# Condition blocks of a routed feed-forward kernel: read from DRAM into block diagonals by DMA, in place of transposes and copies

## The edit

The gathered matrices are stored to a DRAM tensor `cond_sel`, and four DMAs, one for each place q on the diagonal, read them from there into `cond_diag`, in runs of D = 32 floats. All five are issued by ScalarE. The reorders, the eight transposes and the sixteen copies are gone. TensorE waits for the four DMAs ahead of the logit matmuls, where it used to wait for the copies ahead of the last `x_routed`; on ScalarE the issues stand before the last `xt_from_psum`. The semaphores of the old path are dropped, and `sel_out` and `diag_in` are new.

```diff
@@ -47,6 +47,7 @@
     wr_v = w_router.rearrange("(k p) e -> p k e", p=P)
     z_dram = nc.dram_tensor("z_dram", [TOK, H], F32, kind="Internal").ap()
     y_dram = nc.dram_tensor("y_dram", [PAIRS, H], F32, kind="Internal").ap()
+    cond_sel = nc.dram_tensor("cond_sel", [B, C * D], F32, kind="Internal").ap()
     z_view = z_dram.rearrange("(g p) h -> p g h", p=P)
     y_view = y_dram.rearrange("(c g p) h -> p c g h", p=P, c=2)
...
@@ -140,12 +141,9 @@
         gu_bank = [ps_a[:, 2 + n, 0:GU] for n in range(2)]
         ht_bank = [ps_b[0:IH, n, 0:KT * P] for n in range(2)]
         y_bank = [ps_b[:, 2 + n, 0:H] for n in range(2)]
-        M = D // Q
         xt_bank = [ps_b[:, n, :] for n in range(2 * KT)]
-        cond_t = ps_a[:, 3, :].rearrange("p (m b) -> p m b", m=M)
         free_bank = ps_b[:, 2, P:2 * P]
         cond_sb = z_rows[0:B, 4:8, :].rearrange("b n h -> b (n h)")
-        cond_dc = z_rows[0:B, 0:4, :].rearrange("b n h -> b (n h)").rearrange("b (d c) -> b d c", c=C)
         xr_wide = ps_a[:, :, :].rearrange("p k n -> p (k n)").rearrange("p (g r e) -> p g r e", g=G, e=E)
         logit_wide = ps_b[:, :, :].rearrange("p k n -> p (k n)").rearrange("p (g n) -> p g n", g=G)
         logits = bass.AP(ps_b, 0, [[4 * NT, P], [P + E, G], [1, E]])
...
@@ -235,17 +230,9 @@
             e0, k = split_piece(n)
             return d_stage[0:IH, k, e0:e0 + EH, :]
 
-        def columns_first(copy, half, *how):
-            ds = slice(half * D // 2, (half + 1) * D // 2)
-            return copy(cond_dc[:, ds, :], cond_sb[:, :].rearrange("b (c d) -> b d c", c=C)[:, ds, :], *how)
-
-        def diagonal_blocks(copy, rs, *how):
-            for q in range(Q):
-                for r in rs:
-                    src = cond_t[r * C:(r + 1) * C, :, :].rearrange("c m (g q) -> c q g m", q=Q)[:, q, :, :]
-                    dst = cond_diag[q * C:(q + 1) * C, :, q, :].rearrange("c g (m r) -> c r g m", r=Q)[:, r, :, :]
-                    last = copy(dst, src, *how)
-            return last
+        def diagonal_block(queue, q):
+            src = cond_sel.rearrange("(g q) (c d) -> q c g d", q=Q, d=D)[q, :, :, :]
+            return queue.dma_start(cond_diag[q * C:(q + 1) * C, :, q, :], src)
 
         block = ctx.enter_context(nc.Block())
...
@@ -365,12 +352,13 @@
             xt_from_psum(0)
             xt_from_psum(1)
             act.wait_ge(cond_in, DMA)
-            columns_first(act.activation, 0, ACT.Copy).then_inc(dc_act, 1)
+            act.dma_start(cond_sel, cond_sb).then_inc(sel_out, DMA)
             xt_from_psum(2)
+            act.wait_ge(consts, CONST_DIAG)
+            act.wait_ge(sel_out, DMA)
+            for q in range(Q):
+                diagonal_block(act, q).then_inc(diag_in, DMA)
             xt_from_psum(3)
-            act.wait_ge(consts, CONST_DIAG)
-            act.wait_ge(cond_t_ready, 1)
-            diagonal_blocks(act.activation, range(Q // 2), ACT.Copy).then_inc(diag_act, 1)
             for n in range(3):
                 high_parts_gate_up(n)
             act.wait_ge(xr_ready, 1)
...
@@ -445,13 +433,8 @@
 
             xt_from_psum(0)
             xt_from_psum(1)
-            dve.wait_ge(cond_in, DMA)
-            columns_first(dve.tensor_copy, 1).then_inc(dc_dve, 1)
             xt_from_psum(2)
             xt_from_psum(3)
-            dve.wait_ge(consts, CONST_DIAG)
-            dve.wait_ge(cond_t_ready, 1)
-            diagonal_blocks(dve.tensor_copy, range(Q // 2, Q)).then_inc(diag_dve, 1)
             dve.wait_ge(consts, CONST_IOTA)
             dve.tensor_scalar(pos_neg[:, :, :], pos_iota[:, :].unsqueeze(2).broadcast_to((P, P, JC)), -1.0 / P, None,
                               ALU.mult).then_inc(dve_consts, 1)
...
@@ -633,18 +616,10 @@
             x_routed(0)
             x_transposed(2)
             x_routed(1)
-            pe.wait_ge(dc_act, 1)
-            pe.wait_ge(dc_dve, 1)
-            for m in range(M):
-                last = pe.transpose(cond_t[:, m, :],
-                                    cond_dc[:, m * Q:(m + 1) * Q, :].rearrange("b r c -> b (r c)"),
-                                    ident[0:B, 0:B])
-            last.then_inc(cond_t_ready, 1)
             x_transposed(3)
             x_routed(2)
-            pe.wait_ge(diag_act, 1)
-            pe.wait_ge(diag_dve, 1)
             x_routed(3).then_inc(xr_ready, 1)
+            pe.wait_ge(diag_in, Q * DMA)
             pe.wait_ge(xr_done, 1)
             for g in range(G):
                 last = pe.matmul(logit_wide[:, g, :], cond_diag[:, g, :, :].rearrange("p q d -> p (q d)"),
```

More of the change, by code:

```diff
@@ L166, in sorted_ffn_kernel @@
         dve_consts = sem("dve_consts")
-        dc_act = sem("dc_act")
-        dc_dve = sem("dc_dve")
         xt_ready = sem("xt_ready")
@@ L171, in sorted_ffn_kernel @@
         xt_dve = sem("xt_dve")
-        cond_t_ready = sem("cond_t_ready")
-        diag_act = sem("diag_act")
-        diag_dve = sem("diag_dve")
+        sel_out = sem("sel_out")
+        diag_in = sem("diag_in")
         xr_ready = sem("xr_ready")
```

## The program it belongs to

```python
z = einsum('bct,bcd->bdt', x, weights[conditions])        # B=64, C=D=32, T=256
logits = einsum('bsh,he->bse', z, Wr)                     # E=8
top2 of softmax(logits), the two weights divided by their sum
y_e = (silu(z @ Wg[e]) * (z @ Wu[e])) @ Wd[e]             # I=176
out = x + sum over the two chosen experts of weight * y_e
```

## The kernel as it stood

| what | before |
|---|---|
| time, median of 3 runs | 177.17 us (175.34 to 178.94) |
| the profiled execution: time / span of its records | 176.81 us / 175.1 us |
| TensorE, VectorE, ScalarE, GpSimd busy | 74%, 50%, 41%, 56% of the span |
| all DMA | 20,429 packets, 24.61 MB; 2,330 of the packets under 512 B |
| DMA engines busy, 8 to 12 us and 12 to 16 us | 0.90 and 1.03 |
| gather of the 64 matrices, issue to landing | 9.0 us |
| logit matmuls begin / end | 23.37 / 27.2 us |

### Its profile

One profiled execution on the slowest core, in us unless ns is written; L12 is line 12 of the kernel. 1 busy time (PEld: TensorE's weight loads), 2 busy tenths in 40 slices (PEclk: granted clock), 3 DMA queues, 4 the chain that ended last, 5 costly groups with the idle time before them and its releaser, 6 DMA issues.

```text
span 175.1 us, 3246 instructions
## 1 busy us (share of the span) xinstructions
PE 129.9 (74%) x916; PEld 120.5 (69%) x916; DVE 88.3 (50%) x228; ACT 71.9 (41%) x190; POOL 98.9 (56%) x125
## 2 busy tenths in 40 slices
PE   6499469779385999999999999895999898200000
PEld 6499468669384999999999998784998787100000
DVE  1124996792917355555545454242554244008992
ACT  2126964495002455555556545433554445000000
POOL 3877690000878277777777777777777775400000
PEclk9999999999968799999999999999999999855555
DMA  3989974660133222132332332323323322069993
GB/s 118 260 209 334 319 192 110 235 243 0 30 90 90 60 92 94 61 122 92 89 120 85 103 114 66 107 102 110 98 66 110 87 92 85 2 222 385 362 337 132
DMA packets 20429, 24.61 MB, mean 141 GB/s; under 512 B 2330, under 2 KB 18074, under 8 KB 20412
## 3 DMA queue, kind: packets, MB, share of 16 engines
q1 hardware_dynamic: 14476, 12.72, 23.5%
q0 software_dynamic: 3824, 9.58, 17.5%
q10 hardware_dynamic: 2112, 2.10, 3.5%
HBM read 16.00 MB, written 9.31 MB: 145 GB/s over the span
## 4 chain that ended last, share of the span: by engine, by line
PE 53%; DVE 14%; DMA 11%; issue 8%; ACT 5%; POOL 4%; SPq 1%; DVEq 0%; POOLq 0%; ACTq 0%
PE ps_a L718 18%; PE ps_b L740 13%; PE ps_b L606 6%; DMA y_dram<-xt_sb,scatter_idx 5%; PE ps_b L728 5%; PE ps_a L706 4%; DVE x_sb L594 4%; DVE x_sb L598 4%; DMA x_sb<-x 3%; POOL xt_sb L329 3%; DMA d_stage<-y_dram 3%; ACT w_hi L359 2%; PE ps_b L650 2%; PE ps_a L623 2%; ACT cond_diag L247 2%
## 5 line engine op out<-in xcount | busy, mean ns | idle before, releaser
L329 POOL DMA_INDIRECT xt_sb<-z_dram,gather_idx x39 | 40.8, 1047 | 29.1 <-DVE gather_idx L537 17.5
L336 POOL DMA_INDIRECT y_dram<-xt_sb,scatter_idx x39 | 39.0, 1001 | 16.6 <-issue 10.4
L572 DVE TENSOR_TENSOR ht_lo<-ps_b,ht_hi 88x256 fp32r<-88x256 f32 x39 | 16.4, 421 | 36.4 <-ACT ht_hi L413 36.4
L407 ACT ACTIVATE xt_sb<-ps_b 128x256 f32<-128x256 f32 x39 | 15.0, 384 | 28.4 <-DMA y_dram<-xt_sb,scatter_idx 17.6
L718 PE MATMUL ps_a<-w_hi,zt_hi 128*128 x78 | 23.0, 376 | 0.6 <-ACT zt_hi L394 0.6
L740 PE MATMUL ps_b<-w_hi,ht_hi 88*128 x78 | 19.3, 330 | 4.9 <-ACT ht_hi L413 4.8
L565 DVE TENSOR_TENSOR xt_sb<-ps_a,xt_sb 128x176 f32<-128x176 f32 x39 | 13.2, 338 | 13.6 <-ACT xt_sb L401 13.4
L401 ACT ACTIVATE xt_sb<-ps_a 128x176 f32<-128x176 f32 x39 | 12.3, 317 | 18.6 <-PE ps_a L718 18.3
L394 ACT ACTIVATE zt_hi<-ps_a 128x256 fp32r<-128x256 f32 x39 | 15.0, 385 | 11.1 <-PE ps_a L706 10.9
L718 PE MATMUL ps_a<-w_lo,zt_hi 128*128 x78 | 19.2, 328 | 0.0
L718 PE MATMUL ps_a<-w_hi,zt_lo 128*128 x78 | 19.2, 328 | 0.0
(11 more groups left out here) (110 smaller groups left out, 202.1 us busy)
## 6 DMA issues: line engine op xcount, KB each, us to landing
x_sb<-x SPq DMA_DIRECT2D x4, 512.0 KB, 6.9
z_dram<-z_rows SPq DMA_DIRECT2D x4, 512.0 KB, 2.9
gu_stage<-y_dram SPq DMA_DIRECT2D x4, 512.0 KB, 6.3
d_stage<-y_dram SPq DMA_DIRECT2D x4, 512.0 KB, 7.0
out<-x_sb ACTq DMA_DIRECT2D x4, 512.0 KB, 3.7
gu_stage<-w_gate SPq DMA_DIRECT2D x4, 352.0 KB, 5.6
gu_stage<-w_up SPq DMA_DIRECT2D x4, 352.0 KB, 7.2
d_stage<-w_down SPq DMA_DIRECT2D x4, 352.0 KB
```

The source lines that it names most:

```text
L329: pool.indirect_dma_start(out=z_in[:, t % ZB, :], out_offset=None, in_=z_dram, in_offset=bass.IndirectOffsetOnAxis(ap=gather_idx[:, t:t + ...
L336: pool.indirect_dma_start(out=y_dram, out_offset=bass.IndirectOffsetOnAxis(ap=scatter_idx[:, t:t + 1], axis=0), in_=y_sb[:, t % YB, :], in ...
L407: act.activation(y_sb[:, t % YB, :], y_bank[t % 2], ACT.Copy).then_inc(y_done, 1)
L572: dve.tensor_tensor(ht_lo[0:IH, t % 2, :, :].rearrange("p k s -> p (k s)"), ht_bank[t % 2], ht_hi[0:IH, t % 2, :, :].rearrange("p k s -> p ...
```

## On the chip

Change in run time: +5.5%.

| | before | after |
|---|---|---|
| median | 176.25 us (175.01 to 178.94, 4 runs) | 185.48 us (184.97 to 186.48, 4 runs) |
| ratio | | 1.0547 [1.0462, 1.0633] |
| profiled execution: time / span | 176.81 / 175.1 us | 185.21 / 183.4 us |
| logit matmuls begin / first VectorE operation on them | 23.37 / 27.25 us | 30.56 / 35.88 us |
| gather indices written | 43.06 us | 51.68 us |

The change made the kernel 5.5% slower. The whole difference of the two traces is there when the logits are done: they come 8.63 us later (27.25 to 35.88), the gather indices 8.62 us later, and what follows takes as long as before. Some executions run 1 to 2% slower for a reason outside the kernel: the ratios leave them out, a kernel with too few others has no ratio, and where the profiled execution was such a one (the long runs, and the last experiment), only its early stage is read.

The account below looks back on a forecast made before the run. Several engines at once were taken to bound the start of a serial routing chain. Logits 4.6 us late, with weights a few microseconds late mostly in slack, gave 177.2 + 4.8 = 182.0 us, range 177.8 to 187.5.

Parts of the forecast that it names:

- The main cause: Ahead of the logit matmuls: store and four loads of 2,048 small packets beside weights make the logits begin 4.6 us late.
- The store and the issues: On ScalarE: store issued at 12.55 us, 0.26 MB landed near 16.5 us, four loads issued to about 19 us.
- Taking turns: On the DMA engines: 128 small packets each, 45 ns apiece, 5.8 us alone, up to 11.6 us alternating with weight packets.
- From 17.5 us: Loads of the condition blocks: counted from 17.5 us, with a landing latency, the last block is there at about 28 us.
- 4.6 us forecast: Start of the logit matmuls: 4.6 us later than the 23.37 us of before, as they wait for the last block.
- Did the delay reach the end?: From logits to first gather and end: everything hangs on the logits, so the end moves by nearly as much.
- The way to the other side: Small packets overlap with weights, blocks there at 23 us, kernel takes 177 us; within 2% was given 0.28.

Follow-up runs that it names:

- run 1: No experiment: words of "Some executions run 1 to 2% slower", where run is a verb; no kernel was changed and no time belongs to it.
- the long runs: Changed kernel with the four loads as 128 packets of 2 KB into a staging tile, plus four VectorE copies; 181.82 us, ratio 1.0251.
- the last experiment: Changed kernel with later weights held until the blocks landed, plus 15 and 8 spare matmuls; 179.25 us against 177.29, no ratio.

## Afterwards

### Why the prediction was right in its direction and short in its size

Forecast were 4.8 us of delay and 182.0 us; measured were 9.2 us between the medians (176.25 to 185.48 us) and 8.6 us in the traces. The range of 177.8 to 187.5 us and the side held; the delay forecast was half of the one measured.

**The main cause was as forecast.** The condition blocks now come through a store and four loads in 2,048 packets of 128 B, while expert weights fill the same DMA engines. The logit matmuls waited until 30.56 us for them, against 23.37 us for the router copy in the kernel before: 7.2 of the 8.6 us. With the later weights held back until the blocks had landed, and nothing else changed, the blocks were there at 23.15 us. Two ways in which the blocks could have been slow were told apart: 128 packets of 2 KB beside the weights took 8.1 us from first issue to landing, 2,048 small ones with the weights held 6.8 us, small ones beside the weights 13.5 us. It takes both to make it so bad.

**The store and the issues.** Forecast was a landing at 16.5 us and issues until 19 us. The store landed at 17.0 us (11.67 + 5.3) and the issues ended at 19.8 us. Nearly right, in part by luck: the store was issued 0.9 us earlier than the 12.55 us forecast, and took 5.3 us and not 4.

**Taking turns.** Forecast was that each small packet would wait for a weight packet, up to 11.6 us for 128 on each engine, and about 10.5 us from the first packet to the landing. From 20 us to the landing it was 10.5 us, but one for one holds only for a part of it: from 26 to 28 us the two queues moved 368 and 367 packets, from 20 to 24 us 708 weight packets and 1,034 small ones. The Trainium skill says on its page "DMA: Bandwidth & Descriptors", in the section on queues, rings and completion order, that each DMA engine goes round the queues that have work, a packet at a time. The trace agrees for the later stretch, from 24 to 28 us, with 690 weight packets and 735 small ones. The price beneath the forecast was wrong: 45 ns were taken for a small packet, by the mean of the large ones, and with the weights held 1,931 of them went in 2 us, in 93.9% of the engines' time, or 2 x 16 x 0.939 / 1,931 = 16 ns each. That the 10.5 us came out all the same is partly luck. On its own such a load costs little; most of its time beside the weights is the neighbour's packets.

**The step that failed: "From 17.5 us", when the small packets begin.** The forecast had them take turns with the weights from 17.5 us on. They did not begin then. These are SyncE's queue of the changed kernel (q1, the weights) from 17 to 19.8 us, and ScalarE's (q10) from 19 to 20 us and from 20 to 21 us (packets, MB, share of 16 engines):

```profile
q1 hardware_dynamic: 1395, 0.95, 111.8%
```

```profile
q10 hardware_dynamic: 9, 0.00, 0.7%
```

```profile
q10 hardware_dynamic: 245, 0.03, 30.4%
```

From 17 to 19.8 us ScalarE's queue moved none, and the weights went on alone. The small packets came in earnest at about 20 us, 3 us after the first issue, and the last landed at 30.5 us instead of 28: 2.5 us short. It is no fixed delay. With the weights held the first issue was at 16.33 us, and 870 small packets went from 19 to 20 us; with the weights held and spare matmuls it was at 17.60 us, 1.3 us later, and yet 420 packets of that queue went from 19 to 20 us. With too many spare matmuls it was at 18.26 us, and none went until 21 us. What these moments have in common is the weights issued before them: the gate and up weights, in packets of about 0.7 KB (491 packets, 0.34 MB from 19 to 20 us in the changed kernel), were just then running out, and only packets of 1 KB of the down weights followed (132 packets, 0.13 MB from 21 to 22 us). The store did likewise: issued at 11.67 us, it moved nothing until 15 us. So the small packets seem to have stood behind the weights issued ahead of them, on the other queue, and to have taken turns only with the down weights. No run tested this by itself.

**The term that was missing: TensorE's clock.** The sum moved the logit matmuls without making them longer. TensorE had nothing to do from 15.6 to 20.5 us, because ScalarE stood at its wait for the store and the last transposed block lay behind it, and again from 23.9 to 30.56 us. After that the 32 matmuls took 5.28 us instead of 3.84: the granted clock was 0.50, which is 1.2 GHz of 2.4, until 33.6 us, and 1.00 for the rest, 0.71 in the mean, and 5.28 x 0.71 is the 3.7 us that they take at the full clock. With spare matmuls that filled both gaps the clock was 1.00 and the same 32 took 3.74 us. So the clock is the cause of these 1.44 us. (That kernel took 183.07 us instead of 185.48; 1.0 us of this gain is blocks that landed earlier in its trace, not the clock.) The Trainium skill's page "TensorE: Matmul & The Clock Gate", part 1, calls the lower clock the default of an idle engine and the higher one what activity releases; this trace agrees, with 0.50 after the idle time, 1.00 again during the matmuls, and 1.00 throughout with the gaps filled.

Put right, the sum is 4.6 us forecast + 2.5 us for the late start of the packets + 1.44 us for the clock = 8.5 us, where the traces show 8.63 us.

**Did the delay reach the end?** Forecast was that nearly all of it would. The logits came 8.63 us later, the gather indices 8.62 us later, and from there to the end it took 131.7 us instead of 132.0. Right.

**The way to the other side** was that the small packets overlap with the weights, and the blocks are there at 23 us. That is what happened only with the weights held: the blocks were there at 23.15 us, but the kernel still took 180.64 us: the router copy was 0.7 us late, the logits took 5.43 us at a mean clock of 0.69, and what follows the routing took 1.7 us longer than before. With the clock mended too, the router copy came at 25.08 us instead of 23.04 and the logits 2.1 us late: by these two traces ScalarE's place in the hand-over costs 0.7 to 2 us by itself, hidden in the changed kernel behind the loads. No run moved the issues to another engine to test it.

### What to carry to other kernels

A DMA that replaces engine work is to be costed at the moment it runs: look at what fills the DMA engines there, count its packets, as each may wait for one of the neighbour's, and ask what has been issued ahead of it: nothing of these loads moved for 2.8 us after their issue. Where a wait becomes longer, ask what the waiting engine does meanwhile: TensorE came out of these gaps at half clock, and an issue that stands behind a wait in an engine's own program delays the rest of that program. Two trips through DRAM beside a bulk load took 18.9 us here (11.67 to 30.5 us), in place of some 7 us of transposes and copies (12.55 to 19.8 us) on engines that had the time.

### What was not expected of the hardware

- Packets of 128 B without much beside them went at 966 in a microsecond, 16 ns of an engine each; beside weight packets, from 26 to 28 us, at 184 in a microsecond.
- A load in only 128 packets of 2 KB, with the weights held, still took 5.1 us from first issue to landing; the four issues took 2.7 us of that (2.1 to 3.1 us in the runs here). The same load beside the weights took 8.1 us.
- Small packets issued at 17.07 us had not begun at 19.8 us, while SyncE's queue moved 1,395 weight packets from 17 us on: they did not take turns with the weights issued before them.
- Between 24 and 28 us the DMA share was 0.80, not full, while small packets still came at less than 0.6 of the rate of 22 to 23 us (184 against 314 in a microsecond). The small packets are not the reason: with weights alone the kernel before had 0.75 in the same stretch, where only down weights were left (598 packets, 0.59 MB from 24 to 27 us), against 1.03 to 1.09 from 12 to 20 us. So the down weights by themselves seem to leave a part of the engines free. It would fit that the small packets of the free engines went by quickly (two for each weight packet from 21 to 23 us) and the others had to take turns; the profile does not name the engine of a packet, and no run here tested it.
